# Self-attention: output products of groups 3 and 4 as plain float32, and the last three output weights split in other slots

**Profiler page.** One profiled execution on the slowest core, in us unless ns is written; L12 is line 12 of the kernel. 1 busy time (PEld: TensorE's weight loads), 2 busy tenths in 40 slices (PEclk: granted clock), 3 DMA queues, 4 the chain that ended last, 5 costly groups with the idle time before them and its releaser, 6 DMA issues.

```text
span 221.6 us, 3774 instructions; the slowest of 8 cores (220.7 to 221.6 us)
## 1 busy us (share of the span) xinstructions
PE 200.2 (90%) x1192; PEld 160.7 (73%) x1192; DVE 167.1 (75%) x487; ACT 147.9 (67%) x362; POOL 81.6 (37%) x68
## 2 busy tenths in 40 slices
PE   0798998799989999999988888989899999999994
PEld 0445875578767889977777677877788766877783
DVE  1886899946849556778697998689579579797953
ACT  3376696665849998652366685977787496869630
POOL 6210140662111995029319574398771100000000
PEclk9999999999999999999999999999999999999999
DMA  4999999200689220002009912516012599930000
GB/s 88 252 274 340 325 341 328 107 0 0 210 254 305 98 88 3 0 0 95 3 5 257 324 57 85 191 37 224 38 19 123 198 317 317 335 118 0 1 3 24
DMA packets 8996, 32.04 MB, mean 145 GB/s; under 512 B 2320, under 2 KB 2832, under 8 KB 8976
## 3 DMA queue, kind: packets, MB, share of 16 engines
q1 hardware_dynamic: 8976, 31.79, 44.7%
HBM read 31.66 MB, written 0.13 MB: 143 GB/s over the span
## 4 chain that ended last, share of the span: by engine, by line
PE 52%; DVE 26%; ACT 9%; issue 6%; POOL 3%; DMA 2%; SPq 1%; DVEq 0%; ACTq 0%
PE banks L678 27%; DVE w_raw_r L1107 7%; PE banks L899 4%; PE banks L682 3%; PE banks L741 3%; PE banks L882 3%; DVE work L1353 2%; PE banks L769 2%; PE banks L761 2%; PE banks L683 2%; DVE work L1429 2%; DMA x<-in_x 2%; ACT w_hi L428 2%; PE banks L975 2%; DVE work L1427 2%
## 5 line engine op out<-in xcount | busy, mean ns | idle before, releaser
L352 POOL TENSOR_TENSOR w_raw_r<-w_raw,w_hi 128x1024 fp32r<-128x1024 f32 (+2 forms) x18 | 37.8, 2114 | 15.6 <-ACT w_hi L428 15.6
L428 ACT ACTIVATE w_hi<-w_raw 128x768 fp32r<-128x768 f32 (+3 forms) x48 | 40.3, 877 | 0.0
L1107 DVE TENSOR_TENSOR w_raw_r<-w_raw,w_hi 128x768 fp32r<-128x768 f32 (+1 forms) x30 | 31.7, 1090 | 2.3 <-ACT w_hi L428 1.9
L492 ACT ACTIVATE silu_out<-banks,st 128x256 f32<-128x256 f32 (+1 forms) x33 | 15.6, 471 | 21.8 <-PE banks L678 17.3
L417 ACT ACTIVATE work_r<-banks 128x512 fp32r<-128x512 f32 x35 | 20.4, 595 | 13.5 <-PE banks L975 5.7
L678 PE MATMUL banks<-work_r 128*128 128x256 f32 (+1 forms) x144 | 27.8, 332 | 1.6 <-issue 0.6
L1353 DVE CUSTOM_DVE_ANT_0 work<-banks,tables 128x256 f32<-128x256 f32 (+1 forms) x64 | 21.9, 384 | 8.0 <-PE banks L683 4.4
L678 PEld LDWEIGHTS banks<-work_r 128*128 128x128 f32 x144 | 21.4, 189 | 5.2 <-issue 1.3
L345 POOL TENSOR_TENSOR st<-st,neg_half 128x1 f32<-128x1 f32 x16 | 8.8, 554 | 43.2 <-DVE st L1069 43.2
L618 ACT ACTIVATE work<-work 128x256 f32<-128x256 f32 x32 | 15.9, 500 | 7.1 <-DVE work L1353 7.0
L1216 DVE SCALAR_TENSOR_TENSOR hidden<-silu_out,wexp,banks 128x128 f32<-128x128 f32 x48 | 14.4, 342 | 8.1 <-ACT silu_out L492 6.5
(11 more groups left out here) (220 smaller groups left out, 532.9 us busy)
## 6 DMA issues: line engine op xcount, KB each, us to landing
w_raw<-in_weights SPq DMA_DIRECT2D x18, 768.0 KB, 7.7
w_raw<-in_weights SPq DMA_DIRECT2D x20, 512.0 KB, 7.4
work<-in_weights SPq DMA_DIRECT2D x6, 768.0 KB, 12.3
w_raw<-in_weights SPq DMA_DIRECT2D x2, 384.0 KB, 15.9
tables<-in_tables SPq DMA_DIRECT2D x1, 576.0 KB, 17.4
on_all<-in_on_all SPq DMA_DIRECT2D x1, 404.0 KB, 16.2
x<-in_x SPq DMA_DIRECT2D x1, 256.0 KB, 4.7
work<-in_ctx SPq DMA_DIRECT2D x1, 128.0 KB, 2.2
```

The lines of the kernel that those rows point to most:

```text
L352: ins = pool.tensor_tensor(part(j, 1)[:, c], raw_chunk(j)[:, c], f32(part(j, 0))[:, c], ALU.subtract)
L428: ins = act.activation(part(j, 0)[:, c], raw_chunk(j)[:, c], ACT.Copy)
L492: act.activation(silu_out[:, i % 2, 0:ne, :], bank(i % 2, 0, ne * P).rearrange("p (e c) -> p e c", e=ne), func, scale=row_scale(t)).then_i ...
L1107: ins = dve.tensor_tensor(part(j, 1)[:, c], raw_chunk(j)[:, c], f32(part(j, 0))[:, c], ALU.subtract)
```

**Old kernel.**

| what | value |
|---|---|
| median of 3 runs | 223.55 us (223.45 to 223.81) |
| the profiled execution's own time | 223.34 us |
| span of that execution, slowest core | 221.6 us (cores 220.7 to 221.6) |
| TensorE matmul busy | 200.2 us (90%) |
| TensorE weight load busy | 160.7 us (73%) |
| VectorE busy | 167.1 us (75%) |
| ScalarE busy | 147.9 us (67%) |
| GpSimd busy | 81.6 us (37%) |
| DMA | 32.04 MB, mean 145 GB/s |
| granted TensorE clock | 0.998 to 1.0 of full speed on all cores |
| chain that ended last | PE 52%, DVE 26%, ACT 9%, issue 6%, POOL 3% |

**Task.**

```python
q = _rope((h @ Wq).reshape(B, S, 32, 128), pos)
k = _rope((h @ Wk).reshape(B, S, 4, 128), pos)
v = (h @ Wv).reshape(B, S, 4, 128)
...
attn = jax.nn.softmax(jnp.where(causal, scores, -1e9), axis=-1)
o = jnp.einsum('bhqk,bkhd->bqhd', attn, v).reshape(B, S, 32 * 128) @ Wo
x = resid + o
...
act = jax.nn.silu(g) * u
moe = jnp.einsum('tei,te,eih->th', act, wfull, Wd)
```

**Change tried.**

`PLAIN_OUT` goes from 3 to 5: the output weights o3 and o4 join `WHOLE`, are no longer split, and their products read the raw weights and an unsplit copy of the values (`o_plain`). So ScalarE's splits of o3 and o4, VectorE's of o3, GpSimd's of o4, and VectorE's lower parts of the values of groups 3 and 4 leave the program. o5 is split in slot 8 (before: 9), o6 in slot 9 (before: 10), o7 in slot 12 (before: 11).

```diff
-PLAIN_OUT = 3
+PLAIN_OUT = 5
...
 LO_POOL = [CHUNK[k] for k in (
-    "xkv", "xq", "xo", "k", "v", "q0", "q1", "q2", "q3", "q4", "q5", "q6", "o4", "o6", "shared")]
+    "xkv", "xq", "xo", "k", "v", "q0", "q1", "q2", "q3", "q4", "q5", "q6", "o6", "shared")]
...
-S_SPLITS = {1: "q6", 4: "q7", 6: "o3", 8: "o4", 9: "o5", 10: "o6", 11: "o7", 13: "shared"}
+S_SPLITS = {1: "q6", 4: "q7", 8: "o5", 9: "o6", 12: "o7", 13: "shared"}
```

**Effect.** Change in run time: -1.3%.

The changed kernel takes 220.61 us, median of four executions, where the kernel before took 223.50 us beside it. Of the four, one of 243.81 us, in which four cores ran at a granted clock of 0.82 to 0.86, is left out of the ratio, and the median of the other three is 220.53 us. The ratio is 0.9867, 95% interval 0.9854 to 0.9881, so 3.0 us less. The forecast was 221.4 us, with a range of 220.6 to 222.9 us; the ratio times the 223.55 us of before is 220.58 us, just outside it. The forecast gain was 2.1 us, the measured one 3.0 us.

The account below looks back on a forecast made before the run. TensorE was taken to set the pace in self-attention; 0.64 + 0.59 + 1.39 - 0.1 = 2.5 us at best, less 0.4 us, gives 2.1 us: 221.4 us, range 220.6 to 222.9 us, 8 times in 10.

Parts of the forecast that it names:

- That TensorE sets the pace and only its waits are to be won: Self-attention, 128 to 156 us: TensorE's instructions follow each other, and three waits, 2.62 us in all, can be won.
- The first wait: TensorE before the scores at 136.73: 0.64 us, the last keys' lower part being late behind VectorE's split at 131.92.
- The second wait: TensorE before the transposes at 148.50: 0.59 us, from half of o4's split on GpSimd and VectorE's split at 144.34.
- The third wait: TensorE before the transposes at 155.97: 1.39 us, behind o6's half on GpSimd, 2.27 us, beside VectorE's split of o7.
- a queue that forms anew: GpSimd, o6's second half now ahead of the last rotation's sum: 0.4 us taken off the gain.
- the price of the plain product: TensorE, output products of two groups as plain float32 instead of split passes: 0.1 us added to the path for both.
- That TensorE has no wait behind 156 us: TensorE after 156 us: no wait there, so what is won earlier should reach the end.
- The rival, that o7's split in slot 12 opens a new wait of over 3 us in the tail: VectorE waits for ScalarE's upper part, delaying reciprocals and score maxima: 224.3 us; chance of slower by over 0.2% 0.06.

**Why the prediction was right in direction and too small.**

**The main cause.** The gain is the end of three waits of TensorE in the self-attention stretch, and most of it comes from where the output weights are split, not from the work taken out. With the slots alone moved, every split and three-pass product kept (o4 split a slot earlier too), the kernel took 221.16 us (ratio 0.9902). With groups 3 and 4 plain but o5, o6 and o7 split in their former slots it took 224.21 us (ratio 1.0026, no gain; 222.77 us in the one execution of six in which no core's clock fell). The change, which does both, takes 220.61 us (0.9867). In what follows the first wait is the one before the scores of pair 8 (at 136.73 us before), the second the one before the transposes of pair 8 (148.50), the third the one before the transposes of pair 10 (155.97).

**That TensorE sets the pace and only its waits are to be won: right.** Its busy time is 200.0 us after and 200.2 us before. The stretch from the query projection of slot 6 to the last output product went from 43.48 to 40.63 us, 2.85 of the 3.0 us.

**The first wait, put down to VectorE's split of o3 (0.64 us forecast): right cause, larger.** With group 3 alone made plain (223.02 us in all) this wait went, by 0.78 us from start to start, and the two others stayed. With the slots alone moved, o3's split kept, it stayed.

**The second wait (0.59 us forecast), put down to o4's half on GpSimd and to a VectorE split of 1.94 us: right about GpSimd, the other part not needed.** With groups 3 and 4 plain and the former slots kept, VectorE's split of o5 still took 1.94 us in its former place (142.67 us on core 2), and the wait was gone all the same (0.79 us from scores to transposes, 1.55 before). What had gone from GpSimd was o4's half. With the slots alone moved, o4's split kept, this wait ended too.

**The third wait (1.39 us forecast), put down to o6's half on GpSimd beside VectorE's split of o7: right about both pieces, 1.55 us.** From the changed kernel, each was put back alone. The gap from scores to transposes grew by 0.59 us with o7 back in slot 11 (221.43 us in all), by 1.03 us with o6 back in slot 10 (221.88 us), and by 2.01 us with o5, o6 and o7 all back. Two times on GpSimd, read from the traces, account for all of it: how long before the scores the last rotation's sum starts, and how long after the sum's start the normalisation of pair 10 starts.

| kernel | sum starts before the scores | normalisation starts after the sum's start | gap above 0.80 us |
|---|---|---|---|
| changed | 2.23 us | 1.25 us | 0 |
| o7 back in slot 11 | 2.23 us | 2.52 us | 0.59 us |
| o6 back in slot 10 | 1.75 us | 2.49 us | 1.03 us |
| o5, o6 and o7 back (core 1) | 1.75 us | 3.47 us | 2.01 us |
| before | 2.22 us | 3.47 us | 1.55 us |

In the changed kernel the normalisation has about 0.68 us in hand: it ends at 152.02, the transposes start at 152.76, and in the runs in which they wait for it they start 0.06 us after its end. The wait is what the two columns lose against the first row, less that 0.68 us: 1.27 - 0.68 = 0.59; 0.48 + 1.24 - 0.68 = 1.04; 0.48 + 2.22 - 0.68 = 2.02; 0.01 + 2.22 - 0.68 = 1.55. So VectorE's split of o7 and GpSimd's half each move the normalisation by about 1.25 us, and by 2.2 us together. The 0.48 us of a late sum come, as far as the traces show, from a third engine: in both runs with o6 back, ScalarE's upper part of o6 (1.05 us) again stands ahead of the upper part of the queries that VectorE needs before it can turn the last group; no run moved that piece alone. In the kernel before it stood there too, but TensorE was itself held up by the second wait, and the sum came in time; with the second wait gone and the slots kept, 0.46 us of what was won there came back at the third.

**The step that failed: the 0.4 us taken off for "a queue that forms anew" on GpSimd.** I reckoned that o6's second half, now ahead of the last rotation's sum, would hold that sum up. In the trace after, the half ends at 148.82 us (147.54 + 1.28) and the sum starts at 149.73 after 0.91 us of idleness, released by VectorE's rotation. There was no queue, and the term should have been zero.

**The sizes of the waits were read too small, and the price of the plain product too.** I added the idle notes of TensorE's rows, 0.64 + 0.59 + 1.39 = 2.62 us. A matmul's row has a modelled end that runs on into the wait; from start to start the three waits gave 3.09 us. On the other side I put 0.1 us on the two plain products. The first, with the product behind it, went from 3.56 to 3.82 us (153.19 to 157.01), the second from 1.85 us (161.72 to 163.57 before) to 2.08 us (158.60 to 160.68): 0.49 us together. That TensorE has no wait behind 156 us was not quite so either: before the product of group 4 it had waited until VectorE's lower part of the values was done (161.08 to 161.72 before, 158.16 to 158.60 after, 0.20 us), and the plain form needs none. The sum by the traces is 0.79 + 0.75 + 1.55 + 0.20 - 0.49 = 2.80 us, beside 2.85 us measured in the stretch. My sum was 2.62 - 0.1 - 0.4 = 2.1 us. The waits read 0.47 us too small and the price put 0.39 us too low nearly cancel, which is luck; what they leave, the 0.4 us and the 0.20 us make 0.7 us of the 0.9 by which the forecast fell short.

**The rival, that o7's split in slot 12 opens a new wait of over 3 us in the tail, did not come about.** VectorE waits 0.26 us for ScalarE's upper part and splits in 1.23 us, and no row of TensorE from there to the end of the stretch has an idle note.

**What to carry to other kernels.**

Where one engine runs nearly without a break, look at what stands in the helper engines' program order just ahead of the instruction that it waits for; moving that piece to a slot in which the helper is idle can be worth more than removing it. Undo the two halves of a change one by one: here the slots alone gave 2.2 us, the removed work alone nothing (some 0.6 us where no core's clock fell), both 3.0 us. A wait taken away early can come back at a later one whose helper does not move with it, as 0.46 us did here. Where a helper has time in hand, one delay can hide in it and two cannot, so what two delays cost together is not the sum of what each costs alone. Measure a wait from the start of one row to the start of the next, beside the same pair of rows where there is no wait, and not by the idle note.

**What the runs showed of the hardware.**

**A split on VectorE and an operation on GpSimd slow each other.** VectorE's subtraction of two 128x1024 float32 operands in SBUF took 1.22 to 1.23 us with GpSimd idle and 1.94 us where it started while GpSimd's sum of two SBUF operands was running (150.72 beside 150.29 to 151.58, with o7 back in slot 11). GpSimd's half of a split took 1.28 us alone and 2.26 us where VectorE's split had started before it (151.31 beside 150.49 to 152.43, with all splits in their former slots). The Trainium skill, page "SBUF — State Buffer", section "Who interferes with whom", says that a VectorE instruction with two SBUF inputs contends with a GpSimd instruction that reads SBUF, that the shared pair of ports is an exclusive lock, and that the order of issue decides who blocks. This case's trace agrees nearly with the later one standing still until the first is done: in the first case 0.86 us of the other operation were left and the subtraction took 0.72 us longer, in the second 1.12 us were left and the half took 0.98 us longer. So three operations queued across two engines ahead of the normalisation, in the kernel before and with all splits in their former slots: the rotation's sum held up VectorE's split, which held up GpSimd's half.

**Behind a wait of 1.84 us TensorE's clock fell, on some cores.** With groups 3 and 4 plain and the splits in their former slots, TensorE stood idle for 1.84 us before the transposes of pair 10, on all eight cores. On two of them, in the profiled execution, the granted clock was 0.50 from 156 to 158 us, and the next two groups of products took 1.7 us longer than on a core at 1.00. Over the six executions of this kernel 12 of 48 core spans had a mean clock of 0.992; in the profiled executions of the kernels in which this wait was 1.42 us or less no core had a mean under 0.998, and in the kernel before (1.39 us on core 4) the stretches from 150 to 160 us show a granted clock of 1.00. That points at the longer wait, but no run changed the wait alone, and what decides between cores with the same wait stays open. The Trainium skill, page "TensorE: Matmul & The Clock Gate", section "What's actually happening", says that the clock has two levels, 1.2 and 2.4 GHz, and none between; a granted clock of 0.50 and a product of 2.93 us where it took 1.54 us agree.

**A plain float32 product reached beyond its own rows.** From its start to the next row it took 1.54 to 1.55 us, only 0.07 us more than the twelve three-pass matmuls (156.38 to 157.85 before), but the weighted values behind it took 2.27 us and not 2.09 us until the transposes (154.74 to 157.01 in the changed kernel, 157.85 to 159.94 before). Why the matmuls behind it take longer was not tried.
